# Causal attention on one core: score units of 512 columns in a ring of three PSUM banks, and a ring of three banks for maxima and projections

**Profile.** One profiled execution on the slowest core, in us unless ns is written; L12 is line 12 of the kernel. 1 busy time (PEld: TensorE's weight loads), 2 busy tenths in 40 slices (PEclk: granted clock), 3 DMA queues, 4 the chain that ended last, 5 costly groups with the idle time before them and its releaser, 6 DMA issues. The chain is left out here.

```text
span 2817.3 us, 49416 instructions
## 1 busy us (share of the span) xinstructions
PE 1998.0 (71%) x17459; PEld 1377.0 (49%) x17459; DVE 1739.9 (62%) x3421; ACT 1382.9 (49%) x2125; POOL 776.0 (28%) x505
## 2 busy tenths in 40 slices
PE   1677659936756559955677676776665888988968
PEld 1344449934633349942344444444343455555545
DVE  3666533353196533346999999999845666666643
ACT  2111225422112315426999999999823344444441
POOL 1000055320000047142876787667401000000000
PEclk7878779966887559977989999988787899999989
DMA  6000023210030014221000000000000000000001
GB/s 204 1 0 0 0 65 103 76 39 29 0 105 16 0 38 116 63 66 42 12 8 9 8 9 8 8 8 9 1 10 7 10 8 9 10 9 9 10 9 30
DMA packets 112507, 82.11 MB, mean 29 GB/s; under 512 B 46233, under 2 KB 102434, under 8 KB 111906
## 3 DMA queue, kind: packets, MB, share of 16 engines
q1 hardware_dynamic: 104098, 62.48, 8.0%
q0 software_dynamic: 8192, 16.79, 2.0%
HBM read 46.06 MB, written 29.29 MB: 27 GB/s over the span
## 5 line engine op out<-in xcount | busy, mean ns | idle before, releaser
L1810 POOL TENSOR_TENSOR hyp_log_u<-hyp_log_u,hyp_log_e 128x1024 f32<-128x1024 f32 x144 | 340.6, 2365 | 217.4 <-ACT hyp_log_u L1756 214.2
L514 POOL DMA_INDIRECT sent<-all_xn,moe_place x128 | 125.4, 980 | 769.6 <-DVE moe_place L677 731.2
L2741 DVE TENSOR_REDUCE dot_least<-dot_q_ps 128x1 f32<-128x128 f32 (+3 forms) x512 | 242.9, 488 | 150.0 <-PE dot_q_ps L2556 143.9
L624 ACT ACTIVATE moe_h<-moe_h_ps,all_b 128x128 f32<-128x128 f32 x680 | 193.8, 368 | 211.6 <-PE moe_h_ps L568 211.6
L1901 DVE COPY_PREDICATED hyp_dist<-hyp_near,hyp_log_u 128x1024 f32<-128x1024 uint16 x144 | 267.9, 1860 | 0.0
L2692 ACT ACTIVATE dot_weights<-dot_k_ps 128x1024 f32<-128x1024 f32 x160 | 163.8, 1023 | 124.6 <-PE dot_k_ps L2586 121.9
L1626 PE MATMUL hyp_n_ps<-hyp_nq_plain,hyp_nk 128*128 128x64 bf16 (+3 forms) x768 | 115.1, 259 | 128.3 <-DVE hyp_dist L1896 128.3
L1616 PE MATMUL hyp_e_ps<-hyp_nq_marked,hyp_nk 128*128 128x64 bf16 (+3 forms) x768 | 155.6, 265 | 70.8 <-ACT hyp_log_e L1750 26.2
L1870 DVE TENSOR_SCALAR_CACHE_REDUCE hyp_near<-hyp_e_ps 128x1024 bf16<-128x1024 f32 x144 | 175.9, 1222 | 29.1 <-PE hyp_e_ps L1617 19.9
L568 PE MATMUL moe_h_ps<-moe_xt,moe_up_weights 128*128 128x128 f32 x1360 | 185.2, 281 | 7.2 <-DVE moe_xt L703 6.6
L1896 DVE SCALAR_TENSOR_TENSOR hyp_dist<-hyp_n_ps,hyp_half_curve,hyp_log_e 128x1024 f32<-128x1024 f32 x144 | 184.3, 1280 | 1.6 <-ACT hyp_log_u L1756 1.5
(11 more groups left out here) (469 smaller groups left out, 4843.5 us busy)
## 6 DMA issues: line engine op xcount, KB each, us to landing
moe_xs<-sent SPq DMA_DIRECT2D x38, 256.0 KB, 3.1
returned<-moe_ys SPq DMA_DIRECT2D x38, 256.0 KB, 2.5
nys_edge_cols<-in_L_attn_b_adj_cols SPq DMA_DIRECT2D x16, 512.0 KB, 3.7
dot_ks<-dot_kraw SPq DMA_DIRECT2D x128, 32.0 KB, 1.9
sent<-in_x SPq DMA_DIRECT2D x4, 736.0 KB
sent<-in_x SPq DMA_DIRECT2D x2, 1248.0 KB
all_W<-in_L_ffn_W SPq DMA_DIRECT2D x1, 2048.0 KB
sent<-all_xn,moe_place POOLq DMA_INDIRECT x128, 2.2
```

Source lines behind the costliest of these rows:

```text
L624: ins = nc.scalar.activation(h[:, n % 3, j, :], h_ps[:, n % 2, j, :], ACT.Relu, bias=W["b1"][:, bass.ds(e * HC + j, 1)])
L1810: nc.gpsimd.tensor_tensor(a, a, log_e2[:, t % 2], ALU.add).then_inc(sum_done, 1)
L2741: nc.vector.tensor_reduce(least[:, G % 2, i, j:j + 1], o[:, 0:(i + 1) * P], AX.X, ALU.max, negate=True).then_inc(max_done, 1)
```

**Old kernel.**

- time, median of 3 runs: 2817.41 us (2813.23 to 2817.96)
- profiled execution, time: 2819.17 us
- profiled execution, span: 2817.3 us, 49416 instructions, granted clock 0.858
- PE busy: 1998.0 us (71%)
- PEld busy: 1377.0 us (49%)
- DVE busy: 1739.9 us (62%)
- ACT busy: 1382.9 us (49%)
- POOL busy: 776.0 us (28%)

**Computes.**

```python
def _L1_attn_b_ref(x, w_qkv, w_out, b_out):
    N_HEADS = 16
    B, T, D = x.shape
    h = N_HEADS
    Hd = D // h
    qkv = jnp.einsum('btd,de->bte', x, w_qkv).reshape(B, T, 3, h, Hd)
    ...
    scale = 1.0 / jnp.sqrt(jnp.array(Hd, dtype=x.dtype))
    logits = jnp.einsum('bhqd,bhkd->bhqk', q, k) * scale
    mask = jnp.tril(jnp.ones((T, T), dtype=x.dtype))
    big_neg = jnp.array(-10000000000.0, dtype=x.dtype)
    logits = logits + (1.0 - mask)[None, None, :, :] * big_neg
    attn = jax.nn.softmax(logits, axis=-1)
    out = jnp.einsum('bhqk,bhkd->bhqd', attn, v)
    out = jnp.transpose(out, (0, 2, 1, 3)).reshape(B, T, D)
    return jnp.einsum('btd,de->bte', out, w_out) + b_out
...
    x = x + _L1_attn_b_ref(_layernorm(x, axis=-1), L1_attn_b_w_qkv, L1_attn_b_w_out, L1_attn_b_b_out)
```

**Change tried.** The score units become 10 of 512 columns instead of 5 of 1024, and each has its own exponential and its own semaphore count. Their ring `k_ps` has three banks of 512 columns instead of two slots of 1024. The ring `q_ps` for maxima, projections and values has three banks instead of two. The sum of the banks stays 8, the order of parts and side tasks on TensorE stays, and so do the places of the other steps between the parts.

```diff
--- before.py
+++ after.py
@@ -2462,7 +2462,7 @@
     with ExitStack() as ctx:
         s = Store(nc, ctx, "dot")
         ALL = B * GROUPS
-        UNITS = PER + 1
+        UNITS = 2 * (PER + 1)
         TOPS = PER * QT
         AHEAD = 6
         Wq, Wk = (s.sb(n, [C, GROUPS, PER, 4, DH]) for n in ("Wq", "Wk"))
@@ -2474,10 +2474,10 @@
         least, rest = s.sb("least", [P, 2, QT, PER]), s.sb("rest", [P, QT, PER])
         parts = s.sb("parts", [P, 2, QT, 3, PER], BF16)
         shift = s.sb("shift", [P, 2, T], BF16)
-        weights = s.sb("weights", [P, 2, UNITS, 2 * T])
+        weights = s.sb("weights", [P, 2, UNITS, T])
         o_sb, norm = s.sb("o_sb", [P, T]), s.sb("norm", [P, QT, PER])
         O, OT = s.sb("O", [P, QT, HEADS, DH]), s.sb("OT", [C, T])
-        q_ps, k_ps, o_ps, m_ps = s.ps("q_ps", [P, 2, T]), s.ps("k_ps", [P, 2, 2 * T]), s.ps("o_ps", [P, T]), s.ps("m_ps", [P, T])
+        q_ps, k_ps, o_ps, m_ps = s.ps("q_ps", [P, 3, T]), s.ps("k_ps", [P, 3, T]), s.ps("o_ps", [P, T]), s.ps("m_ps", [P, T])
         replicated, cleared, biased, prepared, top_step, norm_step = (s.sem(n) for n in ("replicated", "cleared", "biased", "prepared", "top_step", "norm_step"))
         q_proj, k_proj, q_high, k_high, qs_ready, kraw_ready, v_ps, v_ready = (
             s.sem(n) for n in ("q_proj", "k_proj", "q_high", "k_high", "qs_ready", "kraw_ready", "v_ps", "v_ready"))
@@ -2490,12 +2490,12 @@
 
         def part(u):
 
-            if u < PER:
-                return [(0, u, slice(0, T)), (1, u, slice(T, T + 3 * P)), (3, u, slice(T + 3 * P, 2 * T))]
-            return [(2, j, slice(j * 2 * P, (j + 1) * 2 * P)) for j in range(PER)]
+            if u < 2 * PER:
+                return [(1, u // 2, slice(0, 3 * P)), (3, u // 2, slice(3 * P, T))] if u % 2 else [(0, u // 2, slice(0, T))]
+            return [(2, u % 2 * 2 + n, slice(n * 2 * P, (n + 1) * 2 * P)) for n in range(2)]
 
         where = {(k, j): (u, cols) for u in range(UNITS) for k, j, cols in part(u)}
-        starts = [0, 3, 6, 9, 12]
+        starts = [sum(len(part(v)) for v in range(u)) for u in range(UNITS)]
 
         def side(G, p):
 
@@ -2534,15 +2534,15 @@
 
             def task(key):
                 kind, G, n = key
-                if bank[key] >= 2:
-                    last, b, i = in_order[bank[key] - 2]
+                if bank[key] >= 3:
+                    last, b, i = in_order[bank[key] - 3]
                     if last == "top":
                         pe.wait_ge(max_done, b * TOPS + i + 1)
                     elif last == "values":
                         pe.wait_ge(v_ready, b + 1)
                     else:
                         pe.wait_ge((qs_ready, kraw_ready)[i], b + 1)
-                o = q_ps[:, bank[key] % 2]
+                o = q_ps[:, bank[key] % 3]
                 if kind == "top":
                     g, j, i = G % GROUPS, n // QT, n % QT
                     if n == 0:
@@ -2575,12 +2575,12 @@
             def score(G, u):
                 g = G % GROUPS
                 n = G * UNITS + u
-                if n >= 2:
-                    pe.wait_ge(exp_done, n - 1)
+                if n >= 3:
+                    pe.wait_ge(exp_done, n - 2)
                 if u == 0:
                     pe.wait_ge(shift_ready, G + 1)
                 for i, (k, j, cols) in enumerate(part(u)):
-                    o = k_ps[:, n % 2, cols]
+                    o = k_ps[:, n % 3, cols]
                     nc.tensor.matmul(o, pick[:, j * P:(j + 1) * P], shift[:, G % 2, k * P:T], start=True, stop=False)
                     nc.tensor.matmul(o[:, 0:P], hide[:], ident[:], start=False, stop=False)
                     ins = nc.tensor.matmul(o, ks[:, g, j, k * P:(k + 1) * P], qs[:, g, k * P:T], start=False, stop=True)
@@ -2638,19 +2638,22 @@
                 b = G // GROUPS - 1 if G % GROUPS == 1 and G > GROUPS else None
                 if b is not None:
                     turn_out(b)
-                score(G, 0)
+                for u in range(2):
+                    score(G, u)
                 if b is not None:
                     project_out(b)
                 if G >= 1:
                     contract(G - 1)
-                score(G, 1)
+                for u in range(2, 4):
+                    score(G, u)
                 if G >= 1:
                     spread(G - 1)
-                score(G, 2)
-                score(G, 3)
+                for u in range(4, 8):
+                    score(G, u)
                 if G + 1 < ALL:
                     turn(G + 1)
-                score(G, 4)
+                for u in range(8, UNITS):
+                    score(G, u)
             contract(ALL - 1)
             spread(ALL - 1)
             turn_out(B - 1)
@@ -2689,7 +2692,7 @@
                 act.wait_ge(k_scores, n + 1)
                 if G >= 2:
                     act.wait_ge(o_ready, G - 1)
-                nc.scalar.activation(weights[:, G % 2, u], k_ps[:, n % 2], ACT.Exp, scale=float(DH ** -0.5)).then_inc(exp_done, 1)
+                nc.scalar.activation(weights[:, G % 2, u], k_ps[:, n % 3], ACT.Exp, scale=float(DH ** -0.5)).then_inc(exp_done, 1)
 
             def copy_out(b):
                 act.wait_ge(out_turned, b + 1)
@@ -2708,15 +2711,16 @@
             for G in range(ALL):
                 if G % GROUPS == 1 and G > GROUPS:
                     copy_out(G // GROUPS - 1)
-                weigh(G, 0)
+                for u in range(2):
+                    weigh(G, u)
                 if G >= 1:
                     copy_sums(G - 1)
-                weigh(G, 1)
-                weigh(G, 2)
-                weigh(G, 3)
+                for u in range(2, 8):
+                    weigh(G, u)
                 if G + 1 < ALL:
                     copy_shift(G + 1)
-                weigh(G, 4)
+                for u in range(8, UNITS):
+                    weigh(G, u)
             copy_sums(ALL - 1)
             copy_out(B - 1)
 
```

**Effect.** The kernel now needs 2.4% less time.

The changed kernel takes 2756.6 us (median) against 2817.7 us for the kernel before in the same series: ratio 0.9761, 95% interval 0.9737 to 0.9785. That is 61 us faster, outside the stated range of 2763 to 2790 us on the fast side. One of the four runs of the changed kernel took 2874.95 us at a mean granted clock of 0.757, against 0.850 to 0.861 in the other three; it is left out of the ratio. The profiled execution has a span of 2754.8 us at a mean granted clock of 0.850.

The account below looks back on a forecast made before the run. The prediction took TensorE to set the pace in the last attention. From 2817.4 us it took off 49 us of TensorE's waits for banks and added about 6 us left or newly made: 2774 us, range 2763 to 2790.

Parts of the forecast that it names:

- TensorE sets the pace: Last attention: TensorE busy about 36 of every 40 us, VectorE about 25, ScalarE about 19; its idle time nearly one cause.
- The step that failed: TensorE's waits for banks in the last attention: 26.1 us for kraw, 20.4 for qs, 2.6 for maxima, 49.1 in all.
- a net gain of 43 us: Whole change: 49 us of TensorE's waits gone, less about 6 us left or newly made.
- The idle share: Last attention: TensorE stands idle some 1.5 us of the 15.8 us a group of heads takes.
- 80 to 95% of the waits would go: Three-bank ring for maxima and projections: 39 to 47 of TensorE's 49 us of waits would go.
- 0.7 to 1 us of other work: Three-bank ring: one more score part and one more maximum task run on TensorE before the projection's bank is wanted.
- VectorE would give back 1 to 5 us at the maxima: VectorE, in fixed order, rises from 63% to about 70% busy and may cost 1 to 5 us in waits for maxima.
- ten half-size exponentials cost TensorE next to nothing: Score units: ten exponentials take 6.0 us a group against 5.1, 29 us more on ScalarE, which is idle half the time.
- The forecast's strongest rival: Scores: copies delay exponentials, three half-size banks run out, each group waits 2 us more, 2838 us; chance of slower 0.03.

**Why the forecast was right in its cause and too small in its size.**

The main cause, shown: TensorE had been held up twice in nearly every group of heads, because a maximum task two places behind a projection wanted the projection's PSUM bank while ScalarE's copy (0.60 us) and VectorE's combination (0.75 us) still had it. From the start of the matmul ahead of it to its own start such a task took 1.03 us behind a projection of keys (`kraw`) and 0.92 us behind one of queries (`qs`), 29 times each. In the ring of three the same steps take 0.056 us: 53.7 us of the 71.6 us by which the stage became shorter. With the ring of three put back to two and only the score units changed, the kernel took 2817.1 us, no different from before (ratio 0.9986, 0.9963 to 1.0009).

Point by point:

- That TensorE sets the pace and that its idle time is the wait for a projection's bank: right. Delaying ScalarE's copy of each projection by 0.6 us in the kernel before made it 43 us slower, and the stage 37.8 us, nearly 0.6 us for each of the 64 projections.
- **The step that failed is the size of that wait.** The forecast took 49.1 us from the waits listed for TensorE's matmuls (26.1 for `kraw`, 20.4 for `qs`, 2.6 for maxima) and a net gain of 43 us from that. The same three waits listed for its weight loads are 31.5 + 26.7 + 15.2 = 73.4 us, and 9.1 us after the change, a difference of 64.3 us. From start to start of the matmuls the three delays are 28.6 + 25.1 + 8.6 = 62.3 us, 60 of them behind the start of the stage, where the weight loads list 62.4 us; after the change 3.1 us stand newly behind the keys, so 59 us net. A matmul is shown about 0.16 us longer than the time after which its successor can start (128 columns: 0.22 and 0.06 us; 512 columns: 0.38 and 0.22 us), so each wait loses 0.16 us in the matmul rows, and the wait of about 0.29 us before one maximum task of each group (394 against 109 ns, 8.6 us in all) vanishes nearly whole. The idle share misled in the same way: 35.8 and 36.6 us busy out of 40 seemed to leave 1.5 us in a group of 15.8, and the group became 2.0 us shorter.
- That 80 to 95% of the waits would go: right, 88% by the weight loads. What remains stands at the keys: there the matmul still starts 0.06 us after the combination has ended, 0.11 us late in each group, while at the queries it starts 0.40 us after it. The forecast gave the third bank 0.7 to 1 us of other work to cover the wait with. It covered 0.87 us at the keys (0.98 us late before, 0.11 after) and could have covered 1.21 us at the queries (0.87 us late before, 0.34 us to spare after).
- That VectorE would give back 1 to 5 us at the maxima: it gave nothing back. Waits for maxima fell from 15.2 to 2.8 us, because the third bank also holds the maxima that pile up while VectorE combines. With the projections in a bank of their own and maxima in two, the kernel took 2789.1 us: the steady waits for `kraw` and `qs` were gone, but those for maxima were 49.1 us.
- That ten half-size exponentials cost TensorE next to nothing: right. They were to add 29 us to ScalarE's work and added 19 us (163.8 to 183.1 us), since two in a row overlap. ScalarE rose from 20 to 22 us of 40, and with two score banks instead of three the kernel took 2757.9 us, the same within the measurement (the stage 4 us more).
- The start of the stage was left out of the sum, and with it the clock. From the first projection to the first product with the values it went from 48.7 to 39.0 us, and 7 to 8 us of that are beside the steady waits. From 20 to 37 us after the first projection TensorE's granted clock was 0.60 before the change and 0.99 after it; 4.5 us of the gain are 32 steps without any wait that ran at half the time. Over the runs the length of the start goes with this clock: 52.5 us at 0.50 (projections in a bank of their own), 48.6, 48.7 and 51.3 us at 0.60 (the three kernels with a ring of two, the last with the copy made twice), 45.0 us at 0.79 (the changed kernel with the copy made twice) and 39.0 us at 0.99 (the changed kernel, with three score banks and with two). That shorter waits in the first 20 us brought the full clock earlier is the likely reading; no run changed the clock alone.
- The fall in the total, 61 us, is smaller than that in the stage, 71.6. In the profiled executions the untouched stages took 9 us more after the change than before, inside the 19 us over which they wandered among seven executions (2266.7 to 2286.1 us). All of it lies ahead of the stage, at a mean granted clock of 0.82 instead of 0.83; with two score banks instead of three the stage began at 2167.4 us, earlier than before the change. So nothing shows that the change brings it, and no run separated it.

The forecast's strongest rival, exponentials held up behind copies until the three short banks run out (2838 us), did not appear in any trace; the most that was seen of it is the 4 us with only two score banks.

**What to carry to other kernels.**

Read what a stalled TensorE waits for in the rows of its weight loads, or from start to start of its matmuls: each idle time between matmuls is shown about 0.16 us too short by their modelled ends, here 49 us in all for 73, and short waits vanish. In a ring shared by quick and slow users the depth had to cover the slowest release plus what queues behind it on the reading engine; the check on how much room is left is the time from the release to the next start (0.06 us is none, 0.40 us is some), and an added delay on purpose shows whether it holds. Halving another buffer's unit can be worth nothing in itself and still pay, by freeing the bank that the tight ring needs. Where a stage starts with TensorE at the lower clock, look at the granted clock of its first windows in both kernels: here fewer waits went with an earlier full clock, and matmuls that nobody waited for became shorter too.

**What the runs showed of the hardware.**

- In this stage, at a granted clock of 1.00, matmuls of 128 columns with a weight load of 98 ns each mostly start 55 to 56 ns apart, over hundreds of them. The Trainium skill, "TensorE: Matmul & The Clock Gate", section "Wait — 56ns, not 53.3ns?", has 55.6 ns at that width for back-to-back matmuls; the trace agrees.
- A matmul that waits for VectorE to release a bank starts 0.06 us after the end of that instruction as the trace shows it: before the change in 30 of the 32 cases behind queries and 31 of the 32 behind keys.
- Full busy is not full use: the changed kernel shows 40.00 us of matmul in a window of 40 us, and yet one maximum task in each group starts 0.11 us late there.
- The granted clock of a stretch shows in the step from one matmul to the next. At the start of the stage a matmul of 512 columns took 427 ns at the lower of TensorE's two levels (1.2 GHz) and 216 ns at the higher (2.4 GHz), the same instruction in the two kernels. Before the clock rose for good, the changed kernel had matmuls running for 13.7 of 20 us, with waits of its own between them, and the kernel before for 13.0 of 20 us and then 13.6 of 17 us.
